# A four-layer block on one core: single steps, per-batch norms, ScalarE copies and a new order of all stages

## The chip, the cores and the metric

One core of a Trainium2 chip runs the whole program. Its engines are TensorE (PE; its weight loads are PEld), VectorE (DVE), ScalarE (ACT), GpSimd (POOL) and SyncE (SP, which issues most DMAs). The metric is the device time of one execution in microseconds. It is given as the median of several runs; the profile is of one more execution.

## The reference, cut to what matters

The input x has 4 batches (B) of 256 tokens (S) with 128 features (D); 16 heads of 8 features. Four layers follow each other, each added to x:

```python
# layer 0: hyperbolic transformer block. logmap0(x) = artanh(|x|) x/|x|, expmap0(v) = tanh(|v|) v/|v|
xm = expmap0(layer_norm(logmap0(x)) * (1 + sc) + sh)       # sc, sh, g: from cond @ w_ada
q, k, v = per-head expmap0 of plin(xm, w_q), plin(xm, w_k), plin(xm, w_v)
attn = softmax(qt @ kt / sqrt(8)) @ vt                      # "T" below, no mask
x1 = mobius_add(x, expmap0(g * logmap0(plin(heads(attn), w_o))))
x1 = mobius_add(x1, expmap0(g2 * logmap0(plin(plin(xm2, w_f1), w_f2))))
# layer 1: 8 experts, 2 chosen per token by a router, and a shared one
s = sigmoid(x @ router_w.T + cond @ router_t_w.T); top 2 of s + router_bias; gates = s_sel / sum
out = (shared(x) + sum_e gate_e * rw2_e(gelu(rw1_e(x)))) / 3
# layer 2: x @ W_e plus a row from cond (added to all tokens of a batch)
# layer 3: causal attention with one more key and value, made from cond ("U" below)
scores = q @ [k_img, k].T / sqrt(8), causal; out = softmax(scores) @ [v_img, v] @ c_proj_w
```

## The kernel before, in words

A batch has RT = 2 tiles of 128 tokens; a half h has HB = 2 batches and HT = 4 tiles. All data stay in SBUF between the layers. The work is cut into stages with a name and arguments, such as `T 2 1` (scores and exponentials of batch 2, group 1 of four heads). The text ORDER lists all of them; each engine has a function for the part that it plays in a stage and runs its parts in that order, so each engine's queue is ORDER without the stages in which it has no part. Engines wait for each other by semaphores; an engine that waits holds everything behind it in its queue.

PSUM has eight banks. Four make up a ring of single banks, given out in ORDER to the stages of RING_USES (least recently used first); four make up two pairs of banks for T, M and U. A stage on TensorE waits until the last user of its bank has been copied out, whichever stage that was.

The stages that the prediction speaks of, with their lines in the kernel before:
- `norm`, `atanh`, `variance`, `center` (VectorE L1126 to L1171, roots by `pow` on POOL L446, logarithms on ScalarE L538); `pads` (memset on POOL L386, ones and zeros on ScalarE L515); `consts` (POOL L389 to L400); `vectors`, `adacols`, `ada b` (modulation from cond, L727 to L735, L1117).
- `features 0 b` (transposes to features, ScalarE L567, L568), `usum h` (norms), `clip h`, `clip2 h`, then `qkv h`: four tiles of projection (PE L770, VectorE copy L1202); `qkvsquares` (ScalarE L573), `qkvsums` (VectorE L1208, L1210), `heads` (ask for 1/sqrt, ScalarE L523, L525), `heads2` (a Newton step L1085 to L1087, factors, and Q, K, V L1229, L1232), all per half.
- `parts1`, `parts2` split Q and K into bf16 parts on ScalarE (L590, L597), VectorE (L1246, L1253) and POOL (L425, L436); `stacks` transposes them (PE L787, copies VectorE L1260, ScalarE L604).
- `T b g` (scores PE L810, exponentials ScalarE L615 into PT, which has room for two groups), `Tvalues b g` (product with V L832, copied to OT by VectorE L1265), `Tdone b` (PE L846, VectorE L1285, L1286). `U` is the same for the last layer, with a causal mask on POOL (L469) between exponentials and product; `Udone` is VectorE L1280 to L1283.
- `heads_out`, `resultT`, `result`, `vsquares`, `mobius`, `tanh`, `share`, `sum` (the hyperbolic sum of layer 0), `modulate`, `usquares`, `f1`, `f2norm`, `f2` (PE L868, L876, L887; VectorE L1318), `utt` (three small products with a ScalarE instruction behind each, L672 to L676).
- `logits`, `router`, `router2` (VectorE L1402 to L1425), `rw1` (PE L911, ScalarE L667), `shared`, `gateT`, `gate`, `downs`, `down`, `x3`, `qkv3`, `img b`.
- `M b g` takes the maximum over each token's scores (PE L1004 to L1011, VectorE reduction L1478), `image h` the score of the extra key, `maxparts b` joins and splits them (VectorE L1488 to L1494), `maxT b` writes them as rows by two DMAs; `U b 0` waits for these rows. `eimg`, `outT`, `out` end a batch.

On VectorE a helper `step` issues an instruction and then waits for it before the next one (`c.settle()`); `c.do` issues without a wait. The exponentials load one of three table sets on ScalarE when the set in place doesn't have the function (L499).

```python
            def step(ins, sem=None):
                c.do(ins, sem)
                c.settle()
```

## Time and profile before

| | |
|---|---|
| median of 3 runs | 271.58 us (271.56 to 272.45) |
| profiled execution | 271.24 us |
| its span, first to last instruction | 269.5 us |
| busy, share of the span | PE 75%, DVE 73%, ACT 58%, POOL 29% |
| chain that ended last | PE 34%, DVE 33%, ACT 14%, issue 10%, POOL 6% |

The page also cuts the span in 40 slices; a digit is the busy share in tenths:

```
DVE  3756896856768877585847688588999799849454
ACT  5143659999986863393677342674027724266740
PEclk9999799999985886676859899999999999799999
```

VectorE is fullest in the last third, ScalarE in the first attention. PEclk is TensorE's granted clock, which is low between 80 and 145 us, where TensorE often waits. A share over the whole span says little in a program of such stages; the rows below are cut by stage.

### The profile page before, as it was taken

How to read it: one execution, taken by the hardware profiler on the slowest of the kernel's cores; microseconds unless marked ns; L12 is line 12 of the kernel's file. 1: busy time of each engine (PE TensorE's matmuls, PEld its weight loads, DVE VectorE, ACT ScalarE, POOL GpSimd, SP SyncE). 2: the span in 40 equal slices, each digit the busy share in tenths (PEclk: the TensorE clock that was granted, in tenths of full speed). 3: DMA queues.
4: the chain of work that ended last, by engine and by line, in shares of the span. 5: the costliest groups of instructions: out<-in, count | busy, mean ns of one | idle time of the engine just before them, and what ended most of it. 6: DMA issues, size and time to landing. Idle time of an engine off the chain costs nothing.

```text
span 269.5 us, 4855 instructions
## 1 busy us (share of the span) xinstructions
...
## 2 busy tenths in 40 slices
...
DVE  3756896856768877585847688588999799849454
ACT  5143659999986863393677342674027724266740
...
PEclk9999799999985886676859899999999999799999
...
DMA packets 8677, 5.27 MB, mean 20 GB/s; under 512 B 1771, under 2 KB 8270, under 8 KB 8654
## 3 DMA queue, kind: packets, MB, share of 16 engines
...
q14 instruction: 10, 0.08, 0.1%
...
## 4 chain that ended last, share of the span: by engine, by line
PE 34%; DVE 33%; ACT 14%; issue 10%; POOL 6%; DMA 1%; POOLq 0%; DVEq 0%; ACTq 0%
DVE mword L1478 7%; ACT PT L615 6%; PE PS L832 5%; PE PS L911 4%; PE PS L787 4%; PE PS L972 3%; POOL root_y L446 3%; PE PS L810 3%; ACT stackT L651 2%; PE PS L846 2%; DVE u L1318 2%; DMA x<-in_x 1%; PE PS L1011 1%; PE PS L887 1%; POOL root_y L476 1%
## 5 line engine op out<-in xcount | busy, mean ns | idle before, releaser
L615 ACT ACTIVATE PT<-PS 128x1024 f32<-128x1024 f32 (+1 forms) x64 | 54.8, 927 | 20.0 <-PE PS L810 19.8
L446 POOL TENSOR_TENSOR root_y<-root_s,minus_half 128x4 f32<-128x4 f32 (+1 forms) x14 | 15.9, 1141 | 76.5 <-DVE root_s L1071 71.3
L832 PE MATMUL PS<-PT,V 128*32 128x256 f32 (+1 forms) x512 | 33.3, 381 | 2.2 <-POOL PT L469 1.2
L1478 DVE TENSOR_REDUCE mword<-PS 128x6 f32<-128x768 f32 x32 | 28.5, 947 | 1.9 <-PE PS L1011 1.9
L810 PE MATMUL PS<-stackT 48*128 48x256 bf16 (+2 forms) x256 | 22.0, 270 | 7.6 <-ACT PT L615 6.3
L469 POOL TENSOR_SCALAR_AFFINE_SELECT PT<-PT 128x512 f32<-128x512 f32 x32 | 20.3, 642 | 20.9 <-ACT PT L615 19.9
L832 PEld LDWEIGHTS PS<-PT,V 128*32 128x32 f32 x512 | 14.3, 114 | 15.7 <-issue 7.3
L1265 DVE COPY OT<-PS 128x256 f32<-128x256 f32 x32 | 13.2, 421 | 10.6 <-PE PS L832 10.3
L425 POOL TENSOR_TENSOR raw<-QK,stack 128x256 f32<-128x256 f32 x16 | 10.7, 686 | 35.0 <-ACT stack L590 34.0
L604 ACT ACTIVATE stackT<-PS 128x1024 bf16<-128x1024 bf16 x16 | 15.6, 1035 | 7.8 <-PE PS L787 7.8
L810 PEld LDWEIGHTS PS<-stackT 48*128 48x128 bf16 (+1 forms) x256 | 8.4, 97 | 23.0 <-ACT PT L615 15.0
L787 PE MATMUL PS<-ident,stack 128*128 128x128 bf16 x256 | 15.7, 219 | 3.1 <-POOL stack L436 2.1
L787 PEld LDWEIGHTS PS<-ident,stack 128*128 128x128 bf16 x256 | 14.4, 98 | 5.4 <-POOL stack L436 3.2
L436 POOL TENSOR_TENSOR stack<-raw,stack 128x256 bf16<-128x256 f32 x16 | 10.7, 687 | 20.3 <-ACT stack L597 14.8
L868 PE MATMUL PS<-uT,wf 128*128 128x512 f32 x16 | 12.8, 972 | 4.6 <-ACT uT L556 4.6
L911 PE MATMUL PS<-uT,wT 128*128 128x512 f32 x32 | 16.2, 654 | 0.0
L499 ACT ACT_TABLE_LOAD x10 | 12.8, 1283 | 3.5 <-issue 3.3
L476 POOL TENSOR_TENSOR root_y<-root_s,minus_half 128x8 f32<-128x8 f32 x4 | 6.6, 1640 | 24.6 <-DVE root_s L1329 24.6
L1260 DVE COPY stackT<-PS 128x1024 bf16<-128x1024 bf16 x16 | 10.8, 688 | 3.4 <-PE PS L787 3.2
L1004 PE MATMUL PS<-stackT 51*128 51x256 bf16 x64 | 9.1, 279 | 5.4 <-DVE mword L1478 4.3
L846 PE MATMUL PS<-ident,OT 128*128 128x128 f32 x64 | 9.5, 296 | 4.6 <-DVE OT L1265 4.6
L1011 PE MATMUL PS<-later,ident 128*128 128x256 bf16 x64 | 12.5, 278 | 0.0
...
## 6 DMA issues: line engine op xcount, KB each, us to landing
...
```

The source lines that it names most:

```text
L446: c.do(g.tensor_tensor(roots(root_y, h), roots(root_s, h), minus_half[:, 0:n], ALU.pow), s["root_answered"])
L469: c.do(g.affine_select(out=blocks, in_=blocks, compare_op=ALU.is_ge, fill=0.0, base=0, pattern=[[0, 2], [0, 2], [1, P]], channel_multiplie ...
L604: c.do(a.activation(stackT[:, b // HB, 1, :, n0:n0 + P], rbank16(P, *use).rearrange("p (c n) -> p c n", c=CH), ACT.Copy), ring.emptied_by( ...
L615: c.do(a.activation(PT[:, i % NPT, :, 0:width], pbanks(name, b, gr, j)[:, :, 0:width], ACT.Exp, scale=INV_SQRT_HD), pair.emptied_by(name, ...
L787: m = t_.transpose(rbank16(P, *use)[:, ch * P:ch * P + P], stack[:, i, RT * (b % HB) + r, 2 * ch:2 * ch + 2, :].rearrange("p h k -> p (h k ...
L810: m = t_.matmul(pbanks(name, b, gr, j)[:, e, kc * S:kc * S + S - q0], stackT[r, b // HB, 1, ch, q + kc * P:q + kc * P + P], stackT[r, b // ...
L832: m = t_.matmul(PS[32 * j:32 * j + 32, RING + ring.place(*use), q0:S], V[:, RT * b + kc, 4 * gr + j, :], PT[:, i % NPT, j % 2, kc * S:kc * ...
L846: m = t_.transpose(rbank(*use)[:, gr * P:gr * P + P], OT[:, n % 2, gr, r * P:r * P + P], ident[:])
L911: ring.filled(t_.matmul(rbank(*use), w, uT[:, HN * h:HN * h + HN], start=True, stop=True), *use)
L1011: m = t_.matmul(out[:, e, 0:4 * P].rearrange("p (k n) -> p k n", k=2)[:, :, 0:P], ident16[:], bc(later16[:], 1, 2), start=False, stop=True ...
L1265: c.do(v.tensor_copy(OT[:, b % 2, gr, :], rbank(*use)[:, 0:S]), ring.emptied_by(*use))
L1478: c.do(v.tensor_reduce(mword[:, b, :, 2 * ch:2 * ch + 2].rearrange("p k e -> p e k"), src[:, :, 0:3 * P].rearrange("p e (k n) -> p e k n", ...
```

## The change

- `qkv`, `qkvsquares` and `qkvsums` are now per batch (two tiles); `heads` and `heads2` run in three groups (batch 0, batch 1, batches 2 and 3), each on its own part of the arrays.
- `router2` is 17 stages per half and `maxparts` 7 per batch. Each waits for the one before it by a mark (`c.after`), and not for the instruction just ahead of it in the queue; other stages can stand between them.
- The sums of U are copied from PSUM to OT by ScalarE; those of T stay with VectorE.
- ORDER is new from end to end.

```diff
+GROUPS = ((0, 1), (1, 1), (2, 2))
-RING_USES = {... "qkv": HT, ...
+RING_USES = {... "qkv": RT, ...
@@ Counter
+    def mark(self, *name):
+        self.marks[name] = self.signals[-1]
+
+    def after(self, *name):
+        self.eng.wait_ge(*self.marks[name])
+        def norms(g):
+            b, n = GROUPS[g]
+            h, i = b // HB, RT * (b % HB)
+            n *= RT
+            return h, n, 51 * i, 51 * i + 3 * H * n
@@ scalar
+            def sums_out(b, gr):
+                use = ("Uvalues", b, gr, 0)
+                ring.wait_full(act, *use)
+                if b == 0:
+                    ring.wait_full(act, "Tdone", B - 2, RT - 1)
+                c.do(a.activation(OT[:, b % 2, gr, :], rbank(*use)[:, 0:S], ACT.Copy), ring.emptied_by(*use))
@@ vector
+            def heads(g):
+                h, n, n0, n1 = norms(g)
+                ask_rsqrt(h, hs[:, h, n0:n1 + 3 * n], n1 + 3 * n, n0)
-            def router2(h):
+            def router2(h, part):
+                if part > 0:
+                    c.after("router2", h, part - 1)
+                if part == 0:
+                    dve.wait_ge(s["router_exp"], h + 1)
+                    c.do(v.tensor_scalar(r(1), r(1), 1.0, None, ALU.add))
+                elif part == 1:
+                    c.do(v.reciprocal(r(2), r(1)))
...
+                c.mark("router2", h, part)
-            def maxparts(b):
+            def maxparts(b, n):
-                c.settle()
+                if n > 0:
+                    c.after("maxparts", b, n - 1)
+                if n == 0:
+                    c.after("M", b, GR - 1)
+                    c.after("image", b // HB)
+                    c.do(v.tensor_tensor(mt, by_parity(mword[:, b, 0:2]), by_parity(mimg[:, tt]), ALU.max))
...
+                c.mark("maxparts", b, n)
```

The order before, where the prediction speaks of it:

```
norm 0 2; pads; atanh 0 2; vectors; variance 0 2; adacols; ada 0; center 0 2; clip 0 0; features 0 0; features 0 1; features 0 2;
features 0 3; clip2 0 0; usum 0; qkv 0; qkvsquares 0; qkvsums 0; heads 0; heads2 0; clip 0 1; weights 0; weights 1; weights 2; weights 3;
parts1 0 0; parts1 0 1; usum 1; clip2 0 1; qkv 1; parts2 0 0; parts2 0 1; ada 1; ada 2; qkvsquares 1; stacks 0 0; stacks 0 1; T 0 0; ada 3;
T 0 1; qkvsums 1; heads 1; heads2 1; Tvalues 0 0; T 0 2; Tvalues 0 1; T 0 3; parts1 0 2; Tvalues 0 2; T 1 0; Tvalues 0 3; T 1 1;
parts2 0 2; Tvalues 1 0; T 1 2; parts1 0 3; Tdone 0; Tvalues 1 1; T 1 3; stacks 0 2; Tvalues 1 2; Tvalues 1 3; parts2 0 3; T 2 0; Tdone 1;
...
norm 1 0; atanh 1 0; Tdone 2; Tvalues 3 0; T 3 2; variance 1 0; masks; Tvalues 3 1; T 3 3; center 1 0; Tvalues 3 2; Tvalues 3 3;
modulate 1 0; usquares 1 0; Tdone 3; out_squares 1; heads_out 1; utt; heads_out2 1; resultT 2; resultT 3; clip 1 0; consts; clip2 1 0;
heads_out3 1; result 2; vsquares 0 2; result 3; vsquares 0 3; mobius 0 1; features 1 0; features 1 1; tanh 0 1; share 0 1; sum 0 1;
...
router 0; f2norm 1; router2 0; rw1 0; f2norm2 1; f2 2; shared 0; f2 3; gateT 0; vsquares 1 2; vsquares 1 3; mobius 1 1; downs 0; gate 0;
tanh 1 1; share 1 1; down 0; x3 0; sum 1 1; x1T 2; x1T 3; qkv3 0; parts1 1 0; parts1 1 1; parts2 1 0; shared 1; logits 1; router 1;
stacks 1 0; downs 1; router2 1; M 0 0; rw1 1; gateT 1; gate 1; parts2 1 1; M 0 1; image 0; down 1; M 0 2; x3 1; M 0 3; maxparts 0; qkv3 1;
stacks 1 1; parts1 1 2; parts1 1 3; maxT 0; img 2; M 1 0; M 1 1; M 1 2; img 3; parts2 1 2; parts2 1 3; U 0 0; U 0 1; stacks 1 2; M 1 3;
...
out 1; outT 3; out 2; out 3
```

The order after:

```
pads; norm 0 2; atanh 0 2; variance 0 2; vectors; adacols; center 0 2; ada 0; features 0 0; features 0 1; ada 1; usum 0; features 0 2;
features 0 3; clip 0 0; clip2 0 0; qkv 0; usum 1; qkvsquares 0; qkvsums 0; heads 0; weights 0; clip 0 1; heads2 0; weights 1; weights 2;
parts1 0 0; clip2 0 1; weights 3; qkv 1; qkvsquares 1; qkv 2; parts2 0 0; qkvsums 1; qkvsquares 2; heads 1; qkv 3; stacks 0 0;
qkvsquares 3; heads2 1; T 0 0; qkvsums 2; ada 2; ada 3; img 0; parts1 0 1; T 0 1; parts2 0 1; qkvsums 3; Tvalues 0 0; T 0 2; Tvalues 0 1;
T 0 3; stacks 0 1; Tvalues 0 2; heads 2; heads2 2; T 1 0; Tvalues 0 3; T 1 1; parts1 0 2; Tvalues 1 0; T 1 2; parts2 0 2; Tvalues 1 1;
parts1 0 3; Tdone 0; consts; T 1 3; Tvalues 1 2; stacks 0 2; Tvalues 1 3; parts2 0 3; T 2 0; Tdone 1; out_squares 0; T 2 1; heads_out 0;
stacks 0 3; heads_out2 0; Tvalues 2 0; T 2 2; Tvalues 2 1; resultT 0; resultT 1; T 2 3; heads_out3 0; result 0; Tvalues 2 2; masks; T 3 0;
result 1; Tvalues 2 3; vsquares 0 0; vsquares 0 1; mobius 0 0; T 3 1; Tvalues 3 0; tanh 0 0; T 3 2; share 0 0; Tdone 2; Tvalues 3 1; T 3 3;
sum 0 0; norm 1 0; Tvalues 3 2; Tvalues 3 3; atanh 1 0; Tdone 3; variance 1 0; out_squares 1; heads_out 1; center 1 0; heads_out2 1;
resultT 2; resultT 3; modulate 1 0; usquares 1 0; heads_out3 1; result 2; clip 1 0; result 3; vsquares 0 2; vsquares 0 3; clip2 1 0;
features 1 0; features 1 1; mobius 0 1; tanh 0 1; share 0 1; sum 0 1; norm 1 1; f1 0; atanh 1 1; img 1; img 2; f2norm 0; variance 1 1;
f2norm2 0; f2 0; utt; center 1 1; modulate 1 1; usquares 1 1; clip 1 1; f2 1; vsquares 1 0; vsquares 1 1; clip2 1 1; features 1 2;
features 1 3; mobius 1 0; tanh 1 0; share 1 0; sum 1 0; img 3; f1 1; x1T 0; x1T 1; logits 0; router 0; f2norm 1; router2 0 0; router2 0 1;
router2 0 2; router2 0 3; router2 0 4; router2 0 5; f2norm2 1; f2 2; router2 0 6; router2 0 7; router2 0 8; rw1 0; router2 0 9;
vsquares 1 2; router2 0 10; router2 0 11; router2 0 12; router2 0 13; router2 0 14; router2 0 15; router2 0 16; f2 3; shared 0; gateT 0;
downs 0; vsquares 1 3; mobius 1 1; gate 0; tanh 1 1; share 1 1; down 0; x3 0; sum 1 1; x1T 2; x1T 3; router 1; logits 1; qkv3 0;
parts1 1 0; router2 1 0; parts1 1 1; router2 1 1; router2 1 2; parts2 1 0; shared 1; router2 1 3; router2 1 4; router2 1 5; router2 1 6;
router2 1 7; router2 1 8; parts2 1 1; rw1 1; router2 1 9; stacks 1 0; router2 1 10; router2 1 11; router2 1 12; router2 1 13; stacks 1 1;
router2 1 14; M 0 0; router2 1 15; M 0 1; router2 1 16; M 0 2; gateT 1; M 0 3; gate 1; image 0; maxparts 0 0; maxparts 0 1; maxparts 0 2;
maxparts 0 3; maxparts 0 4; maxparts 0 5; M 1 0; downs 1; down 1; maxT 0; M 1 1; x3 1; M 1 2; U 0 0; maxparts 0 6; qkv3 1; parts1 1 2;
M 1 3; maxparts 1 0; parts2 1 2; maxparts 1 1; maxparts 1 2; maxparts 1 3; Uvalues 0 0; maxparts 1 4; U 0 1; U 0 2; stacks 1 2;
Uvalues 0 1; maxparts 1 5; U 0 3; maxT 1; parts1 1 3; maxparts 1 6; M 2 0; M 2 1; parts2 1 3; Uvalues 0 2; U 1 0; M 2 2; stacks 1 3; M 2 3;
M 3 0; eimg 0; image 1; maxparts 2 0; maxparts 2 1; maxparts 2 2; Uvalues 0 3; U 1 1; Uvalues 1 0; M 3 1; maxparts 2 3; maxparts 2 4;
maxparts 2 5; Udone 0; U 1 2; Uvalues 1 1; U 1 3; maxT 2; M 3 2; M 3 3; Uvalues 1 2; U 2 0; Uvalues 1 3; U 2 1; maxparts 2 6; maxparts 3 0;
maxparts 3 1; maxparts 3 2; eimg 1; eimg 2; outT 0; maxparts 3 3; maxparts 3 4; maxparts 3 5; maxparts 3 6; maxT 3; Uvalues 2 0; U 2 2;
Udone 1; Uvalues 2 1; U 2 3; Uvalues 2 2; U 3 0; Uvalues 2 3; U 3 1; eimg 3; outT 1; Uvalues 3 0; U 3 2; Udone 2; Uvalues 3 1; U 3 3;
out 0; outT 2; Uvalues 3 2; Uvalues 3 3; Udone 3; out 1; out 2; outT 3; out 3
```

## Rows read from the trace of the kernel before

**Rows 1.** Windows of six stretches: PE, PEld, DVE, ACT, POOL busy, clock, DMA share, GB/s

```profile
0.00:43.05 43.05, 25.70 (x140) 16.60 (x141) 28.70 (x90) 21.41 (x35) 13.51 (x23) 0.96 0.37 102
43.05:91.81 48.76, 38.20 (x464) 19.26 (x462) 36.50 (x129) 45.03 (x73) 10.21 (x12) 0.89 0.01 2
91.81:133.74 41.93, 22.63 (x101) 17.03 (x102) 29.91 (x113) 23.18 (x84) 11.67 (x14) 0.75 0.00 1
133.74:169.70 35.96, 33.24 (x133) 18.96 (x132) 23.98 (x101) 18.70 (x50) 5.42 (x8) 0.86 0.00 1
169.70:242.90 73.20, 62.46 (x574) 30.62 (x572) 62.03 (x139) 34.26 (x48) 26.07 (x45) 0.98 0.01 2
242.90:269.50 26.60, 20.47 (x278) 13.68 (x278) 15.52 (x54) 13.39 (x22) 11.54 (x18) 1.00 0.08 22
```

**Rows 2.** Timeline to the first exponentials: start, duration, engine, line, [idle before]

```profile
9.42 0.17 DVE L1147 TENSOR_TENSOR tok<-root_s,root_y 128x8 f32<-128x8 f32 x1 [0.72 <-POOL root_y L446]
9.62 1.50 DVE L1148 TENSOR_SCALAR tok<-tok 128x8 f32<-128x8 f32 x1
...
9.29 1.81 POOL L386 MEMSET stack<- 128x2048 bf16 x1
...
21.60 0.62 DVE L1202 SCALAR_TENSOR_TENSOR qkv<-PS,tok,bias 128x384 f32<-128x384 f32 x1 [0.15 <-PE PS L770]
...
25.35 1.92 DVE L1208 TENSOR_REDUCE hs<-stackT 128x48 f32<-128x384 f32 x4
...
43.05 3.81 ACT L615 ACTIVATE PT<-PS 128x1024 f32<-128x1024 f32 x4
```

**Rows 3.** Groups by form, ScalarE: count, busy us, mean ns, idle before

```profile
L615 ACT ACTIVATE PT<-PS 128x768 f32<-128x768 f32 x32 | 24.0, 811 | 19.8 <-PE PS L810 19.8
L604 ACT ACTIVATE stackT<-PS 128x1024 bf16<-128x1024 bf16 x16 | 15.6, 1035 | 7.8 <-PE PS L787 7.8
L499 ACT ACT_TABLE_LOAD x10 | 12.8, 1283 | 3.5 <-issue 3.3
L590 ACT ACTIVATE stack<-QK 128x768 bf16<-128x768 f32 x8 | 6.6, 851 | 2.6 <-DVE QK L1464 1.8 <-DVE QK L1232 0.8
...
L597 ACT ACTIVATE stack<-raw 128x512 bf16<-128x512 f32 x8 | 5.2, 648 | 3.3 <-POOL raw L425 3.3
...
L556 ACT ACTIVATE x2T<-PS 128x256 f32<-128x256 f32 x4 | 1.5, 386 | 5.2 <-PE PS L749 5.2
```

**Rows 4.** Timeline: utt's last product, ScalarE's center 1 1, VectorE's first f2 2 update

```profile
100.62 1.85 PE L930 MATMUL PS<-cols,condB 128*128 128x8 f32 x8
...
125.80 1.65 ACT L546 ACTIVATE xn<-xr,tok 128x128 f32<-128x128 f32 x4 [3.17 <-DVE tok L1168]
...
153.04 0.61 DVE L1318 SCALAR_TENSOR_TENSOR u<-PS,tok,bias 128x128 f32<-128x128 f32 x2 [1.80 <-PE PS L887]
```

**Rows 5.** Groups by form, VectorE

```profile
L1265 DVE COPY OT<-PS 128x256 f32<-128x256 f32 x32 | 13.2, 421 | 10.6 <-PE PS L832 10.3
...
L1281 DVE TENSOR_TENSOR att<-PS,u 128x128 f32<-128x128 f32 x8 | 2.3, 292 | 0.3
```

**Rows 6.** Timeline of VectorE inside router2 0

```profile
148.69 0.18 DVE L1413 TENSOR_SCALAR rt<-rt 128x32 f32<-128x32 f32 x1
148.78 0.18 DVE L1414 TENSOR_TENSOR rt<-rt 128x32 f32<-128x32 f32 x1
149.00 0.19 DVE L1415 TENSOR_REDUCE rt<-rt 128x4 f32<-128x32 f32 x1
```

**Rows 7.** Timeline of VectorE at M 3 3

```profile
241.04 1.82 DVE L1478 TENSOR_REDUCE mword<-PS 128x6 f32<-128x768 f32 x2 [1.39 <-PE PS L1011]
```

**Rows 8.** Timeline of the tail: first and last of eight groups' exponentials, TensorE's maxT 3

```profile
242.81 1.51 ACT L615 ACTIVATE PT<-PS 128x768 f32<-128x768 f32 x2 [1.82 <-PE PS L810]
...
257.95 1.51 ACT L615 ACTIVATE PT<-PS 128x768 f32<-128x768 f32 x2 [0.68 <-PE PS L810]
...
245.13 0.29 PE L1020 MATMUL PS<-ident,m 128*48 128x128 bf16 x2 [1.07 <-DVE m L1493]
```

More of the change, by code:

```diff
@@ L56 @@
 NORMS = HEADS3 + HT * 3
+GROUPS = ((0, 1), (1, 1), (2, 2))
 PAIR, RING, BANKS = 0, 4, 4
-RING_USES = {"vectors": 1, "adacols": 1, "ada": 1, "usum": 1, "weights": 1, "features": 1, "qkv": HT, "stacks": 2 * RT, "resultT": 1, "result": 1, "f1": 4, "f2norm": 1,
+RING_USES = {"vectors": 1, "adacols": 1, "ada": 1, "usum": 1, "weights": 1, "features": 1, "qkv": RT, "stacks": 2 * RT, "resultT": 1, "result": 1, "f1": 4, "f2norm": 1,
              "f2": 1, "x1T": 1, "logits": 1, "rw1": 4, "gateT": 1, "gate": 4, "shared": 4, "utt": 3, "downs": 1, "Tvalues": 1, "Uvalues": 1, "Tdone": RT, "Udone": RT, "x3": 1, "img": 1,
@@ L69 @@
 ORDER = """
-norm 0 2; pads; atanh 0 2; vectors; variance 0 2; adacols; ada 0; center 0 2; clip 0 0; features 0 0; features 0 1; features 0 2;
-features 0 3; clip2 0 0; usum 0; qkv 0; qkvsquares 0; qkvsums 0; heads 0; heads2 0; clip 0 1; weights 0; weights 1; weights 2; weights 3;
-parts1 0 0; parts1 0 1; usum 1; clip2 0 1; qkv 1; parts2 0 0; parts2 0 1; ada 1; ada 2; qkvsquares 1; stacks 0 0; stacks 0 1; T 0 0; ada 3;
-T 0 1; qkvsums 1; heads 1; heads2 1; Tvalues 0 0; T 0 2; Tvalues 0 1; T 0 3; parts1 0 2; Tvalues 0 2; T 1 0; Tvalues 0 3; T 1 1;
@@ L74 @@
-parts2 0 2; Tvalues 1 0; T 1 2; parts1 0 3; Tdone 0; Tvalues 1 1; T 1 3; stacks 0 2; Tvalues 1 2; Tvalues 1 3; parts2 0 3; T 2 0; Tdone 1;
-out_squares 0; T 2 1; heads_out 0; stacks 0 3; heads_out2 0; Tvalues 2 0; T 2 2; heads_out3 0; Tvalues 2 1; resultT 0; resultT 1; T 2 3;
-result 0; vsquares 0 0; result 1; vsquares 0 1; Tvalues 2 2; T 3 0; mobius 0 0; img 0; tanh 0 0; share 0 0; Tvalues 2 3; T 3 1; sum 0 0;
-norm 1 0; atanh 1 0; Tdone 2; Tvalues 3 0; T 3 2; variance 1 0; masks; Tvalues 3 1; T 3 3; center 1 0; Tvalues 3 2; Tvalues 3 3;
@@ L78 @@
-modulate 1 0; usquares 1 0; Tdone 3; out_squares 1; heads_out 1; utt; heads_out2 1; resultT 2; resultT 3; clip 1 0; consts; clip2 1 0;
-heads_out3 1; result 2; vsquares 0 2; result 3; vsquares 0 3; mobius 0 1; features 1 0; features 1 1; tanh 0 1; share 0 1; sum 0 1;
-norm 1 1; f1 0; atanh 1 1; f2norm 0; variance 1 1; center 1 1; f2norm2 0; modulate 1 1; usquares 1 1; f2 0; clip 1 1; vsquares 1 0; f2 1;
-vsquares 1 1; clip2 1 1; features 1 2; features 1 3; mobius 1 0; tanh 1 0; share 1 0; sum 1 0; f1 1; x1T 0; x1T 1; img 1; logits 0;
```

198 lines of the change are left out of this document (107 added, 91 removed).

## The prediction

> **What bounds the kernel now.** I read the busy times by stretch first [rows 1]. The stretches are cut where one kind of work ends: the load and first projection (to 43.05, the first exponentials), the first attention T (to 91.81, its last ones), two halves of residual sums and feed-forward (to 133.74), router and experts (to 169.70), the maxima M mixed with the first half of the second attention U (to 242.90, the last maximum), and the tail. The reader is to see that no engine is full over the span, but another one in each stretch: ScalarE 45.03 of 48.76 us in T, TensorE 33.24 of 35.96 in the experts, VectorE 62.03 of 73.20 in M. The other three are chains that go from engine to engine. Then I read the timelines at the places where the new order moves something [rows 2, 4, 6 to 8], and durations by shape [rows 3, 5].
>
> The profiled execution took 271.24 us: a span of 269.5 and 1.74 around it. The median of the runs is 271.58, so 0.34 is added at the end.
>
> **To the first exponentials: -6.6.** Before, both batches of half 0 go through qkv, norms, split and 64 transposes before T 0 0. The first qkv copy stands at 21.60, the last head sum ends at 27.27, the first exponential starts at 43.05 [rows 2]. Now batch 0 alone does.
> - Start: the pads' memset (1.81 us on POOL) now runs before x is there; it ran beside a VectorE step of eight elements that took 1.50, where the one before it took 0.17 [rows 2]. That is 1.3 off the chain to the centring; nearly all is handed back, as ada 1 (TensorE, VectorE) now stands ahead of usum 0 and its bank. I take -0.3 for the first qkv copy (-1.0 to +0.4).
> - Two qkv copies and two sums instead of four: four copies and sums took some 5.7 us, half is 2.8; the rest hangs on ScalarE, which squares features of batches 2 and 3 first. I take -4.0 in all up to here.
> - Norms, Newton steps and factors on half the numbers, and Q, K, V of one batch: -1.3. One batch in POOL's split instead of two, with clip 0 1's root no longer ahead of it: -1.2, though qkv 1 and qkv 2 of the next batches now stand in VectorE's queue between the split's parts (two copies each).
> - Transposes: 32 instead of 64, but their second half has to wait for a bank that VectorE frees with qkv 3: 0.
> That is 36.4 (35 to 38.5).
>
> **T: +1.0, so its last exponential ends 5.6 earlier, at 86.2.** ScalarE sets the pace, and what batch 1 no longer does before T it does inside: a stack copy 0.85, a second one 0.65, two transposed copies of 1.04 [rows 3], 3.4 with some overlap. Out go atanh's table load (1.28), now behind T 3 3, and about 1 of the 3.7 idle us, as tanh and share stand between groups of T instead of in front of one. 48.76 + 3.4 - 1.3 - 1.0 = 49.8 from 36.4. The constants on POOL (memsets and selects) move into T; they hold up batch 3's split, which has slack of a group. Bounds for both stretches: -7.5, and -3.0 if the first step falls short and VectorE's longer queue (norms of batches 2 and 3, ada, img 0) stalls ScalarE.
>
> **Residual and feed-forward: +1.5.** Gains: resultT 2 no longer waits behind utt's products (until 102.47 [rows 4]), the constants no longer slow VectorE, batch 3's sums go before modulate; half 1's mobius comes 0.6 earlier against T's end. Losses: the utt stage now stands between f2 0 and center 1 1. On TensorE it waits for f2 0 and then needs three products with a ScalarE instruction behind each, and ScalarE's center 1 1 stands behind the last. Before, ScalarE waited 3.17 there anyhow and began center 1 1 at 125.80 [rows 4]; now f2 0's end plus some 3.3 comes 2.4 later. And f2 1's update, which filled VectorE's wait for clip 1 1's squares, stands behind that wait (about 1). Net +1.5; -1.0 if utt's products find a faster clock than the 0.75 of this stretch, +3.0 if f2 1's product is late as well.
>
> **Experts, half 0: -1.2.** f2 2 goes to TensorE ahead of rw1 0. Before, VectorE waited 1.80 for it at 153.04 [rows 4]; now its update splits the router's steps. TensorE is the bound here and its work is the same, so I take 1.0 of the 1.80, and 0.2 for a table load that tanh 1 0 no longer needs. The load moves to router 0, where ScalarE waits for logits. Bounds -2.5 and +0.5.
>
> **M with U: -2.2.** VectorE's 62.03 [rows 1] changes so: six U copies out, 0.42 each [rows 5], -2.5; img 2 and 3 are done earlier, two of the same shape, -0.8; Udone 0 comes in, eight instructions of at most 0.29 [rows 5], taken at 1.9; steps with other work between them, -1.8. For the last: a step that needs the one before starts 0.22 after it, one that doesn't 0.09 [rows 6]. In the new order some 15 of the 62 steps of router2 and maxparts have another VectorE stage in front of them (the rest stand in a row again): 15 x 0.12. So 58.8 of work.
>
> The Trainium skill ("VectorE: DVE Perf Modes", section "The DRAIN you can't avoid") says that leaving out semaphores between VectorE instructions does not shorten a chain, since the pipe empties after each. By that rule the 1.8 would be 0 and the sum 1.8 longer; the rows' 0.09 against 0.22 speaks otherwise for these small steps. The sum goes by the rows.
>
> Idle time there was 11.2; I take 12.2. Of it 2.4 stand at the start, as logits 1 now goes before qkv3 0; 1.6 at down 1, which stands ahead of maxT 0 and M 1 1 in VectorE's queue and waits for gate 1, downs 1 and down 1 on TensorE; 0.9 at qkv3 1; and six hand-overs from U back to M at 1.2. Each maxT's two transfers on SP's queue go out behind VectorE's copy as before, with nothing queued behind them that is due sooner. M and U share two pairs of banks: M behind a U group waits for its exponentials. The nearest row is M 3 3's wait of 1.39 [rows 7]. 58.8 + 12.2 = 71.0 against 73.2. Bounds: +4.5 (hand-overs at 2.0) and -5.0 (VectorE's idle time halved).
>
> **Tail: +0.3.** Before, eight groups' exponentials went from 242.81 to 259.46, 2.08 us each, with one stall of 1.07 while TensorE waited for the last maxima's parts [rows 8]. That stall goes: other products now stand ahead of maxT 3. But each copy of sums is now 0.39 on ScalarE [rows 3] between two groups, where it waits for the product of the group before last, as the group behind it does. So of the 0.39 about half shows: eight times 0.2 is 1.6, less 1.07 and less 0.2 at the end. Bounds -1.0 and +3.0 (all of it shows).
>
> **The sum.** 269.5 - 5.6 + 1.5 - 1.2 - 2.2 + 0.3 = 262.3; with 1.74 and 0.34 that is 264.4 us.
>
> **The rivals.**
> - T eats the early start. ScalarE is the bound, and if it has to wait for VectorE's and POOL's longer queues between batches, T ends only 1.5 earlier. For it: the norms of batch 1 and the sums of 2 and 3 now lie in T as well. Against it: VectorE was busy only 36.50 of 48.76 there [rows 1]. Time 264.4 + 4.1 = 268.5. Chance 0.13.
> - Slower: the hand-over of the bank pairs. Eight U groups now stand singly or in twos among M's. If each costs VectorE its two exponentials (0.81 each) and 0.9 for scores and signals, 2.5 a group, then 20 us instead of 7.2: 264.4 + 12.8 = 277.2. It decides from 1.8 a group, where all the gain is gone. For it: the 1.39 of rows 7. Against it: that was the end of four groups in a row, and some of the new hand-overs have stacks, parts and maxparts to fill them. Chance 0.10.
> - ScalarE's copies set U's pace: each holds the next group up by 0.39 and its wait of some 0.2, in both halves of U: ten in the tail 6 instead of 0.3 + 0.6: 269.5. For it: ScalarE is in order and waits on TensorE in front of each copy. Against it: it was busy 13.39 of 26.60 in the tail. Chance 0.06.
> - Interleaved steps save nothing (if the VectorE pipe empties between any two): 264.4 + 1.8 = 266.2. It is the rule of the skill's page above. Against it stand rows 6. Chance 0.06.
> - Everything at its good end, with the clock up earlier in the feed-forward: 259. Chance 0.05.
>
> **How the numbers follow.** The forecast has 0.60, with a range of its own of 260 to 268.5: the five pairs of bounds, taken as independent (root of the sum of squares), give 4.6 down and 8.0 up at their far ends; half of the way up is the hand-over's, which is a rival of its own. To hold 8 in 10 I take 260 to 270. A change under 0.5% (1.36 us) can't be told from none. Faster takes nearly all of the forecast and of the good end, most of the first and the fourth rival and half of the third: 0.82. Slower is the hand-over and the ends of the others: 0.11. Between: 0.07.
>
> **What would show it.** The first exponential of T near 36.4 and the last one's end near 86.2; VectorE's step after the first root at 0.2 instead of 1.50; ScalarE's center 1 1 right behind utt's last copy; f2 2's update amid router2; VectorE's work in M near 59 us and its idle time there near 12, in pieces of 1.2 behind U groups; ScalarE's copies of U sums at 0.39. The prediction is wrong if T ends later than 89, or if VectorE's idle time between qkv3 0 and M 3 3 passes 17 us.

## The result and the profile after

The changed kernel took 258.73 us (median of 4 runs, 255.23 to 262.07), the kernel before beside it 272.01 (271.56 to 273.91). The ratio is 0.941, 95% interval [0.931, 0.952]: 5.9% faster. The ratio counts the faster runs only (the medians of all runs differ by 4.9%); why the changed kernel's runs spread over 7 us is one of the questions below. Forecast were 264.4 us, with a range of 260 to 270. The time lies below it.

The profiled execution took 259.84 us with a span of 257.8. The stretches of [rows 1], with one cut moved: the experts now end with half 1's sum, since logits 1 has changed places with qkv3 0. After, by stretch (length, busy us of PE, PEld, DVE, ACT and POOL with counts, granted clock, DMA share, GB/s):

```profile
0.00:36.22 36.22, 20.63 (x106) 13.55 (x106) 23.95 (x89) 18.75 (x34) 10.98 (x19) 1.00 0.43 121
36.22:84.75 48.53, 41.05 (x500) 21.84 (x498) 36.47 (x118) 46.51 (x74) 14.71 (x21) 0.93 0.01 2
84.75:126.39 41.64, 23.48 (x105) 17.41 (x106) 32.24 (x135) 26.02 (x88) 9.93 (x9) 0.69 0.00 1
126.39:160.39 34.00, 31.24 (x116) 17.98 (x116) 23.81 (x101) 17.35 (x47) 5.40 (x8) 0.87 0.00 0
160.39:232.47 72.08, 64.17 (x585) 32.83 (x587) 61.17 (x139) 36.96 (x55) 25.66 (x44) 0.96 0.01 2
232.47:257.80 25.33, 20.75 (x285) 13.17 (x274) 8.84 (x37) 16.33 (x33) 11.93 (x19) 0.97 0.08 23
```

The kernel before, cut at the moved place:

```profile
133.74:167.88 34.14, 31.42 (x116) 17.18 (x116) 23.98 (x101) 17.47 (x47) 5.42 (x8) 0.86 0.00 0
167.88:242.86 74.98, 64.28 (x589) 32.41 (x587) 62.02 (x139) 35.44 (x51) 26.07 (x45) 0.98 0.01 2
```

| stretch | before | after | forecast | measured |
|---|---|---|---|---|
| to the first exponentials | 43.05 | 36.22 | -6.6 | -6.8 |
| T | 48.76 | 48.53 | +1.0 | -0.2 |
| residual, feed-forward | 41.93 | 41.64 | +1.5 | -0.3 |
| experts | 34.14 | 34.00 | -1.2 | -0.1 |
| M with U | 74.98 | 72.08 | -2.2 | -2.9 |
| tail | 26.64 | 25.33 | +0.3 | -1.3 |
| sum | 269.5 | 257.8 | -7.2 | -11.7 |

The reader is to see that the first stretch brings most of the gain and in this profile came out as forecast (in most of the profiles below it is 2.1 to 2.7 shorter than forecast), and that five smaller terms missed: four are better than forecast by 0.7 to 1.8, one is worse by 1.1. Before, the tail was VectorE's and ScalarE's in turn (15.52 and 13.39 busy, [rows 1]); after, VectorE has 8.84 in it and ScalarE 16.33 of 25.33.

### The profile page after: what moved, and what is told of

The parts are those of the page before. It is cut to its first block, busy times and chain, and to the rows that moved or that the text cites. A ratio compares the mean times of both kernels' runs of the same rounds, so it can differ in the third digit from the quotient of the medians.

```text
span 257.8 us, 4866 instructions
## 1 busy us (share of the span) xinstructions
PE 201.3 (78%) x1685; PEld 116.8 (45%) x1685; DVE 186.5 (72%) x615; ACT 161.9 (63%) x328; POOL 78.6 (30%) x120
## 4 chain that ended last, share of the span: by engine, by line
PE 39%; DVE 30%; ACT 18%; issue 6%; POOL 4%; DMA 2%; POOLq 0%; DVEq 0%; ACTq 0%
ACT PT L637 8%; DVE mword L1534 6%; PE PS L861 5%; PE PS L916 3%; PE PS L816 3%; PE PS L839 3%; PE PS L1001 3%; PE PS L875 3%; PE PS L1040 2%; PE PS L764 2%; ACT stackT L626 2%; ACT stackT L680 2%; PE PS L1033 2%; PE PS L799 2%; DMA x<-in_x 2%
## 5 line engine op out<-in xcount | busy, mean ns | idle before, releaser
L1534 DVE TENSOR_REDUCE mword<-PS 128x6 f32<-128x768 f32 x32 | 29.2, 952 | 3.7 <-PE PS L1040 3.3
L489 POOL TENSOR_SCALAR_AFFINE_SELECT PT<-PT 128x512 f32<-128x512 f32 x32 | 20.3, 640 | 36.2 <-ACT PT L637 35.2
L778 PE MATMUL PS<-ident,att 128*128 128x128 f32 x24 | 5.8, 365 | 13.6 <-DVE att L1223 7.2
L940 PE MATMUL PS<-uT,wT 128*128 128x512 f32 x32 | 14.5, 595 | 0.2 <-DVE stackT L1498 0.2
L645 ACT ACTIVATE OT<-PS 128x256 f32<-128x256 f32 x16 | 6.2, 390 | 11.4 <-PE PS L861 11.4
L1040 PE MATMUL PS<-later,ident 128*128 128x256 bf16 x64 | 13.2, 290 | 0.0
L916 PE MATMUL PS<-wf,stackT 128*128 128x128 f32 x64 | 12.4, 373 | 0.0
L897 PE MATMUL PS<-uT,wf 128*128 128x512 f32 x16 | 11.5, 876 | 0.8 <-ACT uT L576 0.5
## 6 DMA issues: line engine op xcount, KB each, us to landing
raw<-in_L_cond_rw SPq DMA_DIRECT2D x2, 256.0 KB, 5.3
wf<-in_L_cond_w_f SPq DMA_DIRECT2D x2, 256.0 KB, 3.5
```

Of the source, the lines that this page charges most:

```text
L489: c.do(g.affine_select(out=blocks, in_=blocks, compare_op=ALU.is_ge, fill=0.0, base=0, pattern=[[0, 2], [0, 2], [1, P]], channel_multiplie ...
L916: m = t_.matmul(rbank(*use)[:, r * P:r * P + P], hT[:, h, i, t0:t0 + P], wf2[:, i, :], start=(i == 0), stop=(i == 3))
L940: ring.filled(t_.matmul(rbank(*use), w, uT[:, HN * h:HN * h + HN], start=True, stop=True), *use)
L1040: m = t_.matmul(out[:, e, 0:4 * P].rearrange("p (k n) -> p k n", k=2)[:, :, 0:P], ident16[:], bc(later16[:], 1, 2), start=False, stop=True ...
L1534: c.do(v.tensor_reduce(mword[:, b, :, 2 * ch:2 * ch + 2].rearrange("p k e -> p e k"), src[:, :, 0:3 * P].rearrange("p e (k n) -> p e k n", ...
```

## The experiments

All ratios are against the kernel before, run on the same chip. "Stretch" means the rows of a table as above.

**again: the changed kernel itself.** 

> The changed kernel itself once more, for the spread of its times and a second profile. Theory: the 255.2 to 262.1 seen so far follow TensorE's granted clock (0.933 to 0.882 over the span), and this is lost in one place, the feed-forward (0.69 there in the profile): median 258 +- 1.5, and a profile whose stretches differ by under 0.5 us except from T's end to the second mobius. Rival: the spread lies in M with U, where TensorE is busy 47 of 55 us: then that stretch differs by 2 us or more between the two profiles.

Median 256.76 (254.88 to 265.36, 6 runs), ratio 0.942 [0.939, 0.945]. Its profile has a span of 255.5. Five stretches differ from the first profile by 0.3 at most; the one that differs is the first, 33.89 against 36.22. Neither theory had that place. Batch 0's qkv projection on TensorE (start, us, instruction, count), the first line from the first profile, the second from this one:

```profile
19.86 2.65 PE L799 MATMUL PS<-wqkv,uT 128*128 128x384 f32 x4
```

```profile
18.50 1.46 PE L799 MATMUL PS<-wqkv,uT 128*128 128x384 f32 x4
```

The same four instructions take 2.65 and 1.46: in one run TensorE still stands at the lower of its two levels (1.2 GHz) here, in the other at 2.4. The column of the granted clock says 1.00 for the start of both; the products' durations show what it was. So 2.3 us of the spread is when the clock first rises. The kernel before's profile has the late rise too: its usum's eight products take 1.77 us, as in the first profile (1.71), where they take 1.02 in this one.

```profile
18.18 1.77 PE L765 MATMUL PS<-ones,u 128*128 128x1 f32 x8
```

Eleven profiles on these pages have the changed kernel's start (the first one, again, dve_u, settled, in_row, settled_hot, f20_late, f22_old, f22_row, h3 and hot). In three of them the first exponentials stand at 36.0 to 36.2, in eight at 33.8 to 34.3. Executions above 260 us of the changed kernel left no profile; that the rest of their time is lost in M is likely from f22_old below, and not shown.

**dve_u: U's sums copied by VectorE.** In VectorE's list:

```diff
-"Tvalues": sums_out, ...
+"Tvalues": lambda b, gr: sums_out("T", b, gr), "Uvalues": lambda b, gr: sums_out("U", b, gr), ...
```

> U's sums copied by VectorE again, all else as changed. Theory: six of the sixteen copies stand before M 3 3, where VectorE sets the pace: 6 x 0.42 = +2.5 us there; the tail from M 3 3 on gains or loses under 0.5; in all +2 to +3. Rival of the prediction (ScalarE's copies hold U's groups up by 0.2 each): the tail gets 1.6 shorter and the whole comes out about +1. Second rival: the order leaves VectorE waits that take the copies in: 0.

Median 261.0 (257.98 to 264.38), ratio 0.957 [0.953, 0.961]. M with U and the tail:

```profile
157.75:229.71 71.96, 63.88 (x593) 32.66 (x591) 62.36 (x145) 35.42 (x49) 26.16 (x44) 0.98 0.01 2
229.71:258.30 28.59, 21.30 (x272) 13.57 (x270) 14.41 (x47) 13.39 (x23) 12.06 (x19) 0.94 0.07 21
```

The profile's span is 2.8 longer than again's, as much as the theory had, but not where it had it: no theory had the tail. In M the copies cost nothing (71.96 against 72.08): VectorE's idle time takes them in, as the second rival said. In the tail they cost 3.26. The tail's beginning in this run (VectorE, POOL, TensorE, ScalarE):

```profile
230.96 0.42 DVE L1303 COPY OT<-PS 128x256 f32<-128x256 f32 x1 [0.92 <-PE PS L861]
...
232.15 0.61 DVE L1553 CAST m<-mtok 128x32 bf16<-128x32 f32 x1
232.79 0.67 DVE L1555 TENSOR_TENSOR mres<-mtok,m 128x32 f32<-128x32 f32 x1
...
230.68 2.75 POOL L489 TENSOR_SCALAR_AFFINE_SELECT PT<-PT 128x512 f32<-128x512 f32 x4 [3.87 <-ACT PT L637]
...
234.71 0.41 PE L1049 MATMUL PS<-ident,m 128*48 128x128 bf16 x2 [2.64 <-DVE m L1559]
...
237.03 1.51 ACT L637 ACTIVATE PT<-PS 128x768 f32<-128x768 f32 x2 [3.81 <-PE PS L839]
```

and in the changed kernel:

```profile
232.94 0.18 DVE L1553 CAST m<-mtok 128x32 bf16<-128x32 f32 x1
...
234.26 1.34 POOL L489 TENSOR_SCALAR_AFFINE_SELECT PT<-PT 128x512 f32<-128x512 f32 x2 [5.07 <-ACT PT L637]
...
235.59 0.29 PE L1049 MATMUL PS<-ident,m 128*48 128x128 bf16 x2
...
233.39 1.51 ACT L637 ACTIVATE PT<-PS 128x768 f32<-128x768 f32 x2
234.78 0.39 ACT L645 ACTIVATE OT<-PS 128x256 f32<-128x256 f32 x1
235.05 1.54 ACT L637 ACTIVATE PT<-PS 128x768 f32<-128x768 f32 x2
```

With the copies on VectorE, a copy waits for its product (0.92), and the last maxima's parts stand behind it. They then run beside POOL's masking, where the cast takes 0.61 instead of 0.18. TensorE waits 2.64 for them with U's products queued behind, and ScalarE 3.81. With the copies on ScalarE, the maxima's parts end before the masking begins, TensorE waits for nothing there, and exponentials and copies follow each other without a gap. Most of the 3.26 is this one stall: the six groups of exponentials behind it, from 237.03 to 248.72, take 1.95 each, where the changed kernel's eight take 1.86.

**settled: a wait after each part.** Behind each `c.mark(...)` of the router's and the maxima's parts:

```diff
                 c.mark("maxparts", b, n)
+                c.settle()
```

> Order as changed, but VectorE waits for every part of the router's choice and of the maxima before it issues the next instruction, as the kernel before did. Theory of the prediction: some 15 parts lose 0.12 us each: +1.8 in M with U. Rival (the row of M with U: VectorE's work there is 61.2 where 58.8 was forecast, so the interleaving saved no work): within 0.5 of the changed kernel.

Median 264.77 (258.74 to 266.19): far more than either theory. Five of the six runs are at 264.4 or above, with a mean granted clock of 0.89 to 0.90; the one at 258.74, about where the theory had it, has 0.94. In the profile (264.79) all other stretches are the same as in the changed kernel's first profile within 0.2, except the first (33.81); M with U has 79.27. That stretch, and three pieces of it:

```profile
158.09:237.36 79.27, 68.48 (x586) 34.80 (x587) 63.49 (x139) 37.51 (x55) 25.59 (x44) 0.90 0.01 2
178.00:180.00 2.00, 0.89 (x10) 0.34 (x10) 1.96 (x4) 0.01 (x1) 0.00 (x0) 1.00 0.00 0
180.00:190.00 10.00, 9.67 (x52) 3.12 (x49) 9.30 (x15) 0.00 (x0) 0.00 (x0) 0.52 0.00 0
190.00:192.00 2.00, 2.00 (x6) 0.84 (x5) 1.55 (x6) 0.00 (x0) 0.00 (x0) 0.86 0.00 0
```

VectorE's work is 63.49 instead of 61.17: 2.3 for the waits. The other 4.9 come with something else. TensorE has worked 0.89 of 2 us, and then its clock stands at half for some ten.

**in_row: the parts in a row again, in the new order of all else.**

```diff
-router2 1 7; router2 1 8; parts2 1 1; rw1 1; router2 1 9; stacks 1 0; router2 1 10; ... M 0 1; router2 1 16; M 0 2;
+parts2 1 1; rw1 1; stacks 1 0; stacks 1 1; M 0 0; M 0 1; router2 1 0; router2 1 1; ... router2 1 16; M 0 2;
```

> The parts of the router's choice stand in a row again at the place of their last one, those of the maxima at the place of the sixth; all other stages stay in the changed order. Theory (the single steps fill VectorE's waits for TensorE and let other stages go ahead): +1.5 to +3 us, as waits of VectorE at M 2 0, qkv3 1 and maxT 1. Rival (it is the order of the other stages that pays): within 0.7.

Median 264.69 (264.3 to 270.0), ratio 0.974 [0.971, 0.976]: 8 us are lost, more than either theory had. M with U and two pieces of it:

```profile
157.19:237.00 79.81, 67.38 (x585) 33.54 (x587) 61.53 (x139) 36.85 (x55) 25.79 (x44) 0.91 0.01 2
178.00:182.00 4.00, 0.58 (x6) 0.14 (x6) 3.48 (x27) 0.00 (x0) 0.00 (x0) 0.99 0.01 2
182.00:192.00 10.00, 9.30 (x36) 3.37 (x37) 9.64 (x21) 0.00 (x0) 0.00 (x0) 0.50 0.00 0
```

While VectorE does the 17 parts in a row, TensorE works 0.58 of 4 us; then it has half its clock for ten. VectorE's work is only 0.4 more than in the changed kernel (61.53 against 61.17), so the single steps are worth little as work. Ten us at half the clock hold back five us of TensorE's work at most (an estimate); what else is in the 7.7 that M lost is not separated here.

**settled_hot: the waits, and TensorE kept busy.** A stage of dummy products into a free bank of the ring:

```diff
-M 0 0; router2 1 15; M 0 1; router2 1 16; M 0 2;
+M 0 0; router2 1 15; hot 0 2; M 0 1; router2 1 16; hot 1 1; M 0 2;
```

> As the run with a wait after each part, and TensorE gets 3 and 2 dummy products (128x512, bf16, into a free bank) where it waits for VectorE ahead of M 0 1 and M 0 2. Theory (of the 6.9 us that the waits cost in M with U, 2.3 are VectorE's work and the rest is TensorE's clock, which fell to half for 10.2 us at 180.3 right after TensorE had idled there): no low clock at 180, M with U 74 to 75 instead of 79.3, median near 260 instead of 264.8. Rival (the waits themselves cost the 6.9): M stays at 79.

Median 260.51 (259.98 to 263.36), ratio 0.960 [0.956, 0.964]. M with U, and the ten us that begin among the dummies:

```profile
161.80:236.36 74.56, 64.47 (x590) 33.04 (x592) 63.03 (x140) 37.39 (x55) 25.60 (x44) 0.98 0.01 2
183.80:193.80 10.00, 9.49 (x61) 3.90 (x58) 9.45 (x18) 0.00 (x0) 0.00 (x0) 1.00 0.00 0
```

As the theory said: VectorE's work is as with the waits (63.03), the clock stays up, and M is 74.56 instead of 79.27. So 4.7 us of the waits' cost are TensorE's clock and 2.5 the waits themselves.

The Trainium skill ("TensorE: Matmul & The Clock Gate", section "HAM oscillation — how this bites in real kernels") says that TensorE's clock drops back when the engine waits between bursts of products, so that the next burst starts slow. The runs agree in direction. Here the waits are short: in settled, none of TensorE's between 178 and 180 is longer than 0.91 us:

```profile
179.02 0.28 PE L1033 MATMUL PS<-stackT 51*128 51x256 bf16 x2 [0.91 <-DVE mword L1535]
```

**f20_late: f2 0's update back in its old place on VectorE.**

```diff
 f2norm2 0; f2 0; utt; center 1 1; modulate 1 1; usquares 1 1;
+f2late 0;    (VectorE's part of f2 0; TensorE's stays at f2 0)
 clip 1 1; f2 1; vsquares 1 0;
```

> VectorE's update for f2 0 (2.0 us in four steps) stands behind usquares 1 1 again, as in the kernel before; TensorE's product and all else as changed. Theory (the feed-forward's missed term: this update now runs while ScalarE has f1's end and center 1 1, and was left out of the sum): T's end to the second mobius 41.7 -> 42.8 to 43.6. Rival (the stretch got shorter by TensorE's faster f1 and norms, 0.7 and 0.8 us by the clock): within 0.4 of 41.7.

Median 263.39 (262.47 to 263.52), ratio 0.968 [0.965, 0.972]. The stretch is 45.25 instead of 41.64, twice what the theory had. VectorE in the changed kernel:

```profile
116.79 0.61 DVE L1356 SCALAR_TENSOR_TENSOR u<-PS,tok,bias 128x128 f32<-128x128 f32 x2 [0.21 <-PE PS L916]
...
120.64 0.42 DVE L1205 TENSOR_TENSOR u<-xn,ada 128x256 f32<-128x256 f32 x1 [1.48 <-ACT xn L566]
...
123.28 0.17 DVE L1100 TENSOR_SCALAR root_s<-tok 128x4 f32<-128x4 f32 x1 [0.83 <-ACT junk L572]
```

VectorE and TensorE in this run:

```profile
122.44 0.61 DVE L1356 SCALAR_TENSOR_TENSOR u<-PS,tok,bias 128x128 f32<-128x128 f32 x2
...
124.45 0.17 DVE L1100 TENSOR_SCALAR root_s<-tok 128x4 f32<-128x4 f32 x1
127.05 0.61 DVE L1356 SCALAR_TENSOR_TENSOR u<-PS,tok,bias 128x128 f32<-128x128 f32 x2 [2.43 <-PE PS L916]
...
123.20 3.75 PE L916 MATMUL PS<-wf,stackT 128*128 128x128 f32 x16 [3.69 <-DVE u L1356]
```

clip 1 1 is asked at 124.45 instead of 123.28, relative to T's end 1.2 later: that is the theory's term. The other 2.4 is a bank. The update empties the bank in which f2 0 stands; utt has the three others of the ring, so f2 1's product waits for it (3.69), and VectorE for f2 1 (2.43).

**f22_old: f2 2 behind rw1 0 again.**

```diff
-router2 0 5; f2norm2 1; f2 2; router2 0 6; router2 0 7; router2 0 8; rw1 0; router2 0 9;
+router2 0 5; router2 0 6; router2 0 7; router2 0 8; rw1 0; f2norm2 1; f2 2; router2 0 9;
```

> f2norm2 1 and f2 2 stand behind rw1 0 again, as in the kernel before; all else as changed. Theory (TensorE is full from logits 0 to gate 0, 16.7 us in both kernels, so the wait of 1.80 that the move took from VectorE was hidden): the second mobius to the end of sum 1 1 stays at 34.0 +- 0.3. The forecast's own value: +1.0.

Median 263.09 (262.15 to 264.36), ratio 0.969 [0.964, 0.973]. The theory's 34.0 did not come out: the stretch is 36.09. The place of the wait on VectorE:

```profile
143.18 0.61 DVE L1356 SCALAR_TENSOR_TENSOR u<-PS,tok,bias 128x128 f32<-128x128 f32 x2 [3.71 <-PE PS L916]
```

But this edit does more than undo: router2's parts 9 to 16 now stand behind that wait, where the kernel before had finished them. It shows what single steps cost when a waiting stage is put among them; it does not test the theory.

Of the 4.9 us that this profile's span (260.4) has over again's, only 2.1 lie in that stretch. M with U took 75.75, and from logits 1 on the order is the changed kernel's:

```profile
160.03:235.78 75.75, 68.25 (x593) 34.63 (x591) 61.25 (x139) 37.23 (x56) 25.66 (x44) 0.91 0.01 2
178.00:180.00 2.00, 1.33 (x12) 0.46 (x12) 2.00 (x4) 0.00 (x0) 0.00 (x0) 1.00 0.00 0
180.00:190.00 10.00, 9.80 (x47) 3.26 (x48) 9.29 (x20) 0.00 (x0) 0.00 (x0) 0.51 0.00 0
```

The clock fell here as in settled, with every single step in its place. TensorE's waits just ahead are those of the changed kernel (0.59, 0.20 and 0.29), whose clock stayed up there in both of its profiles. So the single steps do not keep the clock up by themselves, and a fall like this one, with 3.7 us in M, is one that the changed kernel's own order can have.

**f22_row: from router 0 to half 1's sum the old order.**

```diff
-router2 0 5; f2norm2 1; f2 2; router2 0 6; ... rw1 0; router2 0 9; vsquares 1 2; ... router2 0 16; f2 3; shared 0;
+router2 0 5; router2 0 6; ... router2 0 16; rw1 0; f2norm2 1; f2 2; shared 0; f2 3; gateT 0; vsquares 1 2;
```

> From router 0 to sum 1 1 the order of the kernel before (the 17 parts in a row, then rw1 0, f2norm2 1, f2 2, shared 0), all else as changed. The run before this one with only f2 2 moved had half of the router's parts behind f2 2 and took 36.1 us there. Theory (TensorE is full there; the order of VectorE's steps doesn't matter as long as none is late for it): second mobius to the end of sum 1 1 34.0 +- 0.3, as in both kernels. The forecast's value: +1.0 to +1.2.

Median 256.99 (255.09 to 257.52), ratio 0.945 [0.941, 0.950]. The experts' stretch of this run, and behind it that of the run hot, in which this part is as in the changed kernel:

```profile
123.47:155.87 32.40, 28.71 (x116) 16.38 (x116) 23.90 (x101) 17.47 (x47) 5.41 (x8) 0.94 0.00 1
```

```profile
123.37:155.75 32.38, 28.91 (x116) 16.15 (x116) 23.76 (x101) 17.34 (x47) 5.41 (x8) 0.94 0.00 1
```

Both had the same clock, 0.94, and 32.40 and 32.38 us. So f2 2's place and the split of router2 0 change nothing here: VectorE's wait of 1.80 [rows 4] was hidden behind TensorE. The four runs spread over 2.4 us, without any dummy product. The distance from both to 34.0 is the clock, 0.94 against 0.87: here TensorE sets the pace.

**h3: new order up to x1T 3, then the old one.** ORDER is the new one up to and with x1T 3, and behind it the old order's remaining stages.

> Changed order up to x1T 3, then the order of the kernel before, with the parts in a row; U's sums still copied by ScalarE. Theory (in M with U the new order and its single steps pay, in the tail the copies on ScalarE): from the end of sum 1 1 to M 3 3 some 75 us as in the kernel before, tail 25 to 26 against 26.6 before; in all +3 to +4 against the changed kernel. Rival (the copies off VectorE pay in M too): M 72.5. If TensorE's clock falls at the router's parts as in the run with all parts in a row: M 79 to 80.

Median 263.63 (260.72 to 265.54), ratio 0.961 [0.956, 0.967]. M with U and the tail:

```profile
158.08:236.81 78.73, 68.75 (x585) 33.94 (x583) 58.59 (x131) 37.49 (x58) 26.15 (x45) 0.89 0.01 2
236.81:263.40 26.59, 20.69 (x278) 13.64 (x278) 11.32 (x44) 16.06 (x32) 11.48 (x18) 1.00 0.08 22
```

In M the clock fell, as the last sentence had it (0.89 over the stretch). The tail is 26.59, not 25 to 26: in the old order the copies on ScalarE gain nothing in the tail (26.64 before). Its eight groups of exponentials, from 236.79 to 253.10, take 2.04 each, against 2.08 before [rows 8]. In the new order the copies on ScalarE gain 3.26, and the new order without them costs 1.95 (28.59 against 26.64). The gain in the tail belongs to the two together.

**warm_start, warm2, warm_ff2: dummy products in TensorE's waits.** Products of the identity into a bank that T, M and U don't use at the time:

```diff
+warm 0 8;     (8 products; warm2 and warm_ff2: 18)
 vectors;
...
+warm 0 8;     (warm2 and warm_ff2: 16)
 adacols;
+warm 0 4;     (ahead of features 0 0, warm2 and warm_ff2 only)
```

> The changed kernel with 8 dummy products on TensorE ahead of vectors and 8 ahead of adacols, where it waits for loads. Theory (the first stretch was 36.22 in one profile and 33.89 in the other because the clock rose at 22.3 and 16.8 us; the first qkv products took 2.65 and 1.46): with the clock up by 13 us the first exponentials come at 32.5 to 33.5 in every run, and the spread of the times shrinks at its upper end by some 2 us. Rival (the chain hangs on the loads): 33.9 to 36.2 as now.

Median 256.42 (256.0 to 261.57), ratio 0.945 [0.940, 0.949]. The first exponentials came at 36.01. In two pieces of the start the clock stood at half again, the second time until behind the first qkv products:

```profile
8.40:11.80 3.40, 3.18 (x8) 0.90 (x6) 1.76 (x11) 0.49 (x2) 1.03 (x2) 0.50 0.32 77
...
15.20:22.00 6.80, 6.80 (x20) 4.71 (x21) 3.50 (x11) 3.80 (x9) 1.01 (x1) 0.50 0.90 247
```

> The changed kernel with 18 dummy products ahead of vectors, 16 ahead of adacols and 4 ahead of features 0 0, so that TensorE has no idle stretch from 2 to 15 us. Theory (with 8 and 8 the clock rose at 4.9 and fell again at 8.4 and 15.2, each time behind an idle stretch, so the first stretch stayed at 36.0): no low clock before 36, first exponentials at 33 or earlier, qkv's first four products 1.46. Rival (the clock falls whatever TensorE does there): 36.0 again.

Median 257.19 (five runs from 254.79 to 258.79, and one of 981.58, whose cause is open), ratio 0.941 [0.937, 0.946]. No low clock from 7.5 to 36 any more, but the first exponentials at 33.76: not earlier than in the profile of again. Behind the products stand the loads and the chain through VectorE and POOL. So the dummies gain nothing beyond the early rise; that they bring it about in every run, one profile does not show.

> As the last, and dummy products in TensorE's waits between T's end and logits 0 too (24 ahead of resultT 2, 16 ahead of features 1 0, 8 ahead of f2norm 0, 10 ahead of features 1 2, 3 ahead of logits 0). Theory (half clock in 0.69 of that stretch costs f1, f2, utt's products and half of the experts, where TensorE is the bound): f1 0 3.6 instead of 5.88 us, f2 0 1.95 instead of 3.05; T's end to the second mobius 41.7 -> 39, from there to the end of sum 1 1 34.0 -> 31.5; median near 250. Rival (the dummies stand in front of the products and delay them): 42 to 44 and 34.

Median 256.6 (254.11 to 261.97), ratio 0.941 [0.937, 0.946]. f2 0's product took 2.03 instead of 3.05, but the stretch only shrank from 41.64 to 40.81: the feed-forward is a chain in which TensorE's share is small. The experts have 32.38 instead of 34.00, as f22_row and hot have without dummies there.

**hot: the changed kernel with the dummies of settled_hot.** 

> The changed kernel with 3 and 2 dummy products ahead of M 0 1 and M 0 2. Theory (the changed kernel's runs above 259 us, 3 of 10, are those in which the clock falls at the router's parts, 4.7 us, as in the runs with waits and with rows): no run above 259, median 256 to 257.5. Rival (the spread comes from elsewhere): again runs of 260 to 265.

Median 256.11 (254.61 to 257.39), ratio 0.942 [0.938, 0.947]. No run is above 259, where 4 of the changed kernel's 10 were. That agrees with the theory and doesn't settle it: f22_row, without dummies, has none in four either. And a run of the changed kernel with the clock up in M but a late rise at the start took 259.84, and no late rise is in this run's profile (34.24). Its M with U is 74.29 at a clock of 0.93: here the clock stood at half from 205.6 on, another place. f22_row has the same 74.29 at 0.93, so this place does not come from the dummies.

**best: all dummies together.** 

> All dummy products together: at the start, in the feed-forward's waits and ahead of M 0 1 and M 0 2. If both theories hold: start 33.6, T 48.0, feed-forward 40.8, experts 32.4, M with U 72 to 72.5, tail 25.4: span 252.4, and every run between 253.5 and 256; median 254.5 +- 0.7.

Median 254.86 (254.18 to 257.62), ratio 0.940 [0.936, 0.944]. Span 252.6; by stretch:

```profile
0.00:33.75 33.75, 26.91 (x144) 14.67 (x144) 23.83 (x89) 18.67 (x33) 10.96 (x19) 1.00 0.47 130
...
81.68:122.42 40.74, 28.71 (x164) 16.81 (x164) 32.35 (x135) 26.16 (x88) 9.93 (x9) 1.00 0.00 1
122.42:154.80 32.38, 29.50 (x119) 15.95 (x119) 23.76 (x101) 17.30 (x47) 5.40 (x8) 0.95 0.00 1
154.80:227.24 72.44, 65.40 (x591) 34.41 (x592) 61.09 (x139) 36.96 (x55) 25.63 (x44) 0.96 0.01 2
```

Every stretch is as expected. The median is 1.9 below that of again, and the runs spread over 3.4 us instead of 10.5. The two ratios' intervals overlap, so that the median is better is not shown. The spread is smaller, but f22_row had 2.4 without dummies, so that they are the cause is not shown either. One run (257.62) is above the expected 256, and its cause is open.

## Why the prediction was wrong, step by step

**To the first exponentials (-6.6): right in this profile, by luck in the clock.** 36.22 for 36.4, the first qkv copy at 21.50 for 21.3, and the step behind the first root took 0.17 instead of 1.50. But the sum has no term for TensorE's clock. It fits because the rise is late in both profiles that are compared; in the eight with an early rise the first exponentials stand at 33.8 to 34.3, 2.1 to 2.7 ahead of the forecast.

**T (+1.0; measured -0.2): one copy too many.** ScalarE's work was forecast at 47.1 and is 46.51. Two more transposed copies of 1.04 were charged; the stretch holds six of them after and five before, so one. Idle were 2.0 for the 2.7 that the sum left.

**Residual and feed-forward (+1.5; measured -0.3): the second half has the wrong sign.** From T's end to center 1 1 it is 34.93 instead of 33.99, +0.9, with center 1 1 right behind utt's last copy as forecast. From there to the second mobius 1.2 were gained where 1.0 was charged. The prediction named f2 1's update, which loses its cover. It overlooked f2 0's, 2.0 us of VectorE, which the same move takes out of that place and puts where VectorE waits for TensorE and ScalarE anyway. f20_late puts it back: 1.2, and 2.4 more through a bank.

**Experts (-1.2; measured -0.1): a wait that another engine hid was paid out.** The prediction said that TensorE is the bound and its work the same, and still took 1.0 of VectorE's 1.80. f22_row: nothing.

**M with U (-2.2; measured -2.9): two terms missed in opposite directions.** VectorE's work came out at 61.17, not 58.8, and the idle time fell by 2.0 (from 12.96 to 10.91) where it was to rise by 1.0. The term of the work that failed is the 1.8 of the interleaved steps. If each instruction of router2 and maxparts in this stretch is counted from the end of the one in front of it where the two overlap, they take 8.80 us in the kernel before, 9.06 in the changed one, and 8.41 in in_row, where they stand in a row: against the kernel before nothing was saved. So the rival that the steps save nothing has the saving right, though for another reason than an emptied pipe: starts 0.09 apart are in the rows [rows 6]. The same small steps are slow beside POOL (0.5 to 0.67 instead of 0.2; in this stretch five of the 21 parts of the maxima, two before). A wait behind each part would cost 1.9 (63.03 against 61.17), but that compares within the new order, and not with the kernel before. The reductions, too, took 29.2 instead of 28.5; why is open. The idle time was mis-sized at the hand-overs from U back to M: six at 1.2 were charged. All waits of VectorE for M's products together (us, times, longest):

```profile
DVE mword L1534 <- PE PS L1040: 3.3, 5, 2.1
```

The slower rival, 2.5 a hand-over, falls by the same line. That TensorE's clock can fall in M was in no case of the prediction: with it at half for some ten us M took 74.29 (f22_row and hot) to 79.81 (in_row).

**Tail (+0.3; measured -1.3): the sign of the copies.** The prediction charged ScalarE's copies with 0.2 a group against a pace of 2.08 [rows 8], as if ScalarE had set that pace. It had not: two exponentials are 1.51, and ScalarE then waited for the next scores (0.68 in rows 8). After, the copy stands in that gap, and a group takes 1.51 + 0.39 on ScalarE and little else: from 233.39 to 248.30 eight groups, 1.86 each. With the copies on VectorE the groups behind the stall take 1.95, so a copy on ScalarE costs no 0.2 here; it takes 0.1 off. The larger part is the stall, which goes as forecast, but only with the copies off VectorE: dve_u has the new order and a stall of 3.81. The rival in which the copies set U's pace has the engine right and the cost wrong: it had 269.5.

Of the 5.7 us between 264.4 and 258.73, 4.5 are these terms in the profiled execution. The remaining 1.1 is that execution's place among the runs (259.84).

**The range.** The bounds of M, +4.5 and -5.0, do not follow from the reasons beside them: six hand-overs at 2.0 instead of 1.2 give -2.2 + 4.8 = +2.6, and an idle time of 6.1 instead of 12.2 gives -8.3. With these, the same root of squares gives 7.1 down and 6.5 up, so 257 to 271, and the time lies inside.
